# Layer norm statistics of a gated RWKV and expert block: from VectorE's batch norm instructions to summing passes on ScalarE, with the shifts on GpSimd

## The chip, the cores and the metric

The kernel runs on one core of one Trainium2 chip. The metric is the device time of one execution in microseconds (us); of the kernel before there are three runs and one profiled execution. The engines are TensorE (PE, matmuls; PEld is its weight load), VectorE (DVE), ScalarE (ACT), GpSimd (POOL) and SyncE (SP, which issues the DMAs).

## What is computed

The input x has 16 sequences of 128 tokens with 256 channels. Two blocks follow each other, each behind a layer norm over the channels and a gate:

```
x = x + tanh(g_xattn) * wkv(time_decay, time_first, k=layernorm(x), v=ctx)      # an RWKV scan over the 128 tokens
x = x + tanh(g_ffn)   * moe(layernorm(x))                                        # 32 experts, inner width 96, 8 best of them

layernorm(x) = (x - mean(x)) / sqrt(var(x) + 1e-5)
moe: for each expert e:  acc += (silu(x @ Wg[e]) * (x @ Wu[e])) @ Wd[e] * combine[:, e]
```

All 32 experts are computed for every token; the routing weight of most is zero. Float32 operands of the expert matmuls are split into two float16 halves (hi and lo), and each product is three matmuls (hi by hi, lo by hi, hi by lo).

## The kernel before

**Tiling.** The sequences are worked on in 8 pairs (p = 0 to 7) of 256 tokens for norms and scan, and in 4 groups (g = 0 to 3) of 512 tokens, two pairs each, for the experts. The expert weights stand as 24 slices (j); a slice and a group make a unit (n = 24g + j, 96 units). A unit is 6 matmuls into `ps_gate`, 6 into `ps_up` and 6 into `ps_acc`.

**One pair's way to its group.** DVE takes mean and variance of `x_nat` (`dve_stats1`), POOL raises variance + eps to the power -1/2 (`pool_rsqrt`, tile `rs`), DVE multiplies it with -mean (`dve_shift1`, tile `nm`), ACT applies both as scale and bias (`act_norm1`, L246), PE transposes the result (`pe_keys`, L636), ACT takes exp, DVE runs the scan and writes the residual into `xT` (L455). For the second norm PE transposes back (`pe_natural`, L648, into `ps_h`), then come `dve_stats2`, `pool_rsqrt`, `dve_shift2`, `act_norm2` (L265), PE's transposes `pe_normalised` (L656), `act_x_high` (L271) and `dve_x_low` (L459). After the second pair of a group come the router's matmuls (`pe_logits`, L666).

**Opening and loop.** The order on each engine is written by hand; every engine executes its own list in order, and semaphores tie the lists together. Pairs 0 to 3 have their norms (and 0 and 1 their scans) in an opening without expert matmuls, except the second norms of pairs 2 and 3. Then one loop, written once for each engine, runs m from -6 to 95. In step m PE does the gate and up matmuls of unit m + 6 and the down matmuls of unit m; ACT does `act_silu` (L287) of unit m + 6 and `act_high` (L294) of unit m + 1; DVE multiplies, splits and weights. Between these a table of offsets, `pair_at(m, first, second)`, places the work for the coming pairs: the even pair of a group at offset `first`, the odd one at `second`, counted from 24 steps and a lead of 6 before its group. So pair 3's `act_norm2` stands in step 15, pair 5's in step 39, and PE's `pe_normalised` for each one step later:

```
def base(g):
    return NJ * g - 24 - LEAD
if (p := pair_at(m, 12, 21)) is not None:     # ACT
    act_norm2(act, p)
if (p := pair_at(m, 13, 22)) is not None:     # PE, ahead of gate_up(m + LEAD)
    pe_normalised(pe, p)
```

POOL also makes the low halves of the first six weight slices (`pool_weight_low`, L353); in the opening two of them wait on `sums_ready`, which DVE raises ahead of its reciprocals.

Of the kernel before, what the change touches and what calls it, by code (L numbers as in the profile page):

```python
# [6 lines left out]
F16 = mybir.dt.float16  # L7
# [53 lines left out]
def rwkv_moe_kernel(nc, x, xt, ctx, params, gate_wt, weights, out):  # L61
    with ExitStack() as st:
        def sb(name, shape, dt=F32):
            return st.enter_context(nc.sbuf_tensor(name, shape, dt))
# [4 lines left out]
        def sem(name):  # L69
            return st.enter_context(nc.semaphore(name))  # L70
# [22 lines left out]
        ve1, ve2 = sb("ve1", [P, NP, PAIR, 1]), sb("ve2", [P, NP, PAIR, 1])  # L93
        rs1, rs2 = sb("rs1", [P, NP, PAIR, 1]), sb("rs2", [P, NP, PAIR, 1])
        nm1, nm2 = sb("nm1", [P, NP, PAIR, 1]), sb("nm2", [P, NP, PAIR, 1])

        par = sb("par", [P, 8])
        gate_w = sb("gate_w", [P, KH, NE])
# [44 lines left out]
        u_ready, rate_ready, keep_ready = sem("u_ready"), sem("rate_ready"), sem("keep_ready")  # L143
        lam_ready, gates_ready, gate_split = sem("lam_ready"), sem("gates_ready"), sem("gate_split")
        wh_ready, wl_pool, wl_dve = sem("wh_ready"), sem("wl_pool"), sem("wl_dve")
        var1_ready, rs1_ready, nm1_ready, xn1_ready = (sem(n + "1_ready") for n in ("var", "rs", "nm", "xn"))
        var2_ready, rs2_ready, nm2_ready, xn2_ready = (sem(n + "2_ready") for n in ("var", "rs", "nm", "xn"))
        kT_ready, F_ready, x2_ready = sem("kT_ready"), sem("F_ready"), sem("x2_ready")
        nat_ready, xnT_ready, xh_ready, xl_ready = (sem(n + "_ready") for n in ("nat", "xnT", "xh", "xl"))
        lg_ready, below_ready, exp_ready = sem("lg_ready"), sem("below_ready"), sem("exp_ready")  # L150
# [3 lines left out]
        sums_ready, half_done = sem("sums_ready"), sem("half_done")  # L154
        hh_ready, hl_ready, down_done = sem("hh_ready"), sem("hl_ready"), sem("down_done")
        evac_ready, out_done = sem("evac_ready"), sem("out_done")
        dve_step = sem("dve_step")


        def base(g):  # L160
# [72 lines left out]
        def weight_high(act, j):  # L233
# [4 lines left out]
                last = nc.scalar.activation(stage, stage, ACT.Copy, scale=WSCALE)  # L238
            last.then_inc(wh_ready, 1)

        def act_norm1(act, p):
            act.wait_ge(nm1_ready, p + 1)
            if p >= 2:
                act.wait_ge(kT_ready, p - 1)
            for i in range(PAIR):
                last = nc.scalar.activation(xn1[:, p % 2, i, :], x_nat[:, p % XRING, i, :], ACT.Identity,  # L246
                                            bias=nm1[:, p, i, :], scale=rs1[:, p, i, :])
            last.then_inc(xn1_ready, 1)
# [46 lines left out]

        @block.scalar
        def _(act):
            act.dma_start(par[:], params).then_inc(par_loaded, 16)
# [12 lines left out]
            nc.scalar.activation(gate_hi[:], gate_w[:], ACT.Copy, scale=WSCALE).then_inc(gates_ready, 1)  # L311
            act.wait_ge(u_ready, 2)
            act_exp(act, 0)
            act_exp(act, 1)
            for j in range(4):
                weight_high(act, j)
            act_norm2(act, 0)
            act_x_high(act, 0)
            weight_high(act, 4)
            act_norm2(act, 1)  # L320
            act_norm1(act, 2)
            act_x_high(act, 1)
            act_exp(act, 2)
            act_norm1(act, 3)
            weight_high(act, 5)
            for m in range(-LEAD, NU):
                if (g := routed_at(m, 0)) is not None:
                    act_route_exp(act, g)
                if (p := pair_at(m, 1, 8)) is not None and p > 2:
                    act_exp(act, p)  # L330
                if (g := routed_at(m, 3)) is not None:
                    act_comb(act, g)
                if m + LEAD < NU:
                    act_silu(act, m + LEAD)
                if 0 <= m + 1 < NU:
                    act_high(act, m + 1)
                if (p := pair_at(m, -1, 0)) is not None and p > 3:
                    act_norm1(act, p)
                if (p := pair_at(m, 12, 21)) is not None:
                    act_norm2(act, p)  # L340
                if (p := pair_at(m, 13, 22)) is not None:
                    act_x_high(act, p)
                if POOL_LOW <= m + 10 < NJ:
                    weight_high(act, m + 10)


        def pool_rsqrt(pool, ve, rs, p, ready, done):
            pool.wait_ge(ready, p + 1)
            nc.gpsimd.tensor_tensor(rs[:, p], ve[:, p], halfpow[:].unsqueeze(2), ALU.pow).then_inc(done, 1)  # L349

        def pool_weight_low(pool, j):
            pool.wait_ge(wh_ready, j + 1)
# [7 lines left out]

        @block.gpsimd
        def _(pool):
            nc.gpsimd.memset(halfpow[:], -0.5).then_inc(consts_set, 1)
            nc.gpsimd.memset(ident[:], 0.0).then_inc(consts_set, 1)
            pool.wait_ge(consts_set, 2)
# [4 lines left out]
            nc.gpsimd.memset(F[:, 0, :, :, 0:1], 0.0)  # L370
            nc.gpsimd.memset(F[:, 1, :, :, 0:1], 0.0).then_inc(consts_set, 1)
            for p in range(2):
                pool_rsqrt(pool, ve1, rs1, p, var1_ready, rs1_ready)

            pool.wait_ge(sums_ready, 1)
            pool_weight_low(pool, 0)
            pool_weight_low(pool, 1)
            pool_rsqrt(pool, ve2, rs2, 0, var2_ready, rs2_ready)
# [3 lines left out]
            pool_rsqrt(pool, ve1, rs1, 2, var1_ready, rs1_ready)  # L382
            pool_rsqrt(pool, ve2, rs2, 1, var2_ready, rs2_ready)
            pool_rsqrt(pool, ve1, rs1, 3, var1_ready, rs1_ready)
            pool_weight_low(pool, 4)
            pool_weight_low(pool, 5)
            for m in range(-LEAD, NU):
                if (p := pair_at(m, -3, -2)) is not None and p > 3:
                    pool_rsqrt(pool, ve1, rs1, p, var1_ready, rs1_ready)
                if (p := pair_at(m, 10, 19)) is not None:  # L390
                    pool_rsqrt(pool, ve2, rs2, p, var2_ready, rs2_ready)


        def stats(ch, src, st_, mv, p):
# [7 lines left out]
        def dve_stats1(dve, ch, p):  # L402
            dve.wait_ge(x_loaded[p], 16)
            stats(ch, x_nat[:, p % XRING], st1, mv1, p)
            nc.vector.tensor_scalar(ve1[:, p], mv1[:, p, :, 1:2], EPS, None, ALU.add).then_inc(var1_ready, 1)

        def dve_stats2(dve, ch, p):
            dve.wait_ge(nat_ready, p + 1)
            stats(ch, tail_at(p).rearrange("p (s c) -> p s c", c=C), st2, mv2, p)
            nc.vector.tensor_scalar(ve2[:, p], mv2[:, p, :, 1:2], EPS, 1.0 / (XSCALE * XSCALE), ALU.add,  # L410
                                    ALU.mult).then_inc(var2_ready, 1)

        def dve_shift1(dve, p):
            dve.wait_ge(rs1_ready, p + 1)
            nc.vector.scalar_tensor_tensor(nm1[:, p], mv1[:, p, :, 0:1], -1.0, rs1[:, p], ALU.mult,
                                           ALU.mult).then_inc(nm1_ready, 1)

        def dve_shift2(dve, p):
            dve.wait_ge(rs2_ready, p + 1)
            nc.vector.scalar_tensor_tensor(nm2[:, p], mv2[:, p, :, 0:1], -1.0, rs2[:, p], ALU.mult,  # L420
                                           ALU.mult).then_inc(nm2_ready, 1)

        def dve_values(dve, ch, p, kh):
            dve.wait_ge(ctx_loaded[p], 16)
# [99 lines left out]
        def _(dve):  # L524
# [37 lines left out]
            dve_stats2(dve, ch, 0)  # L562
            dve_sums(dve, ch, 1, 0)
            dve_sums(dve, ch, 1, 1)
            dve_shift2(dve, 0)
            dve_inverse(dve, ch, 0, sums_ready)
            dve_inverse(dve, ch, 1)
            dve_mix(dve, ch, 0)
            dve_mix(dve, ch, 1)
            dve_residual(dve, 1)  # L570
            dve_x_low(dve, 0)
            dve_stats1(dve, ch, 2)
            dve_stats2(dve, ch, 1)
            dve_shift1(dve, 2)
            dve_shift2(dve, 1)
            dve_stats1(dve, ch, 3)
            dve_shift1(dve, 3)
            dve_x_low(dve, 1)
            for m in range(-LEAD, NU):
                if m > 0 and m % NJ == 0:  # L580
# [12 lines left out]
                    dve_route_spread(dve, ch, g)  # L593
                if POOL_LOW <= m + 9 < NJ:
                    dve_weight_low(dve, m + 9)
                if (p := pair_at(m, -3, -2)) is not None and p > 3:
                    dve_stats1(dve, ch, p)
                if (p := pair_at(m, -2, -1)) is not None and p > 3:
                    dve_shift1(dve, p)
                if (p := pair_at(m, 11, 20)) is not None:  # L600
                    dve_shift2(dve, p)
                if (p := pair_at(m, 2, 9)) is not None:
                    dve_values(dve, ch, p, 0)
                    dve_values(dve, ch, p, 1)
# [11 lines left out]
                if (p := pair_at(m, 8, 17)) is not None:  # L616
                    dve_mix(dve, ch, 0)
                    dve_mix(dve, ch, 1)
                    dve_residual(dve, p)
                if (p := pair_at(m, 10, 19)) is not None:  # L620
                    dve_stats2(dve, ch, p)
                if 0 <= m + 3 < NU:
                    dve_h(dve, m + 3)
            dve_evacuate(dve, NG - 1)
# [156 lines left out]
```

## Time and profile before

| what | value |
|---|---|
| median of three runs | 437.24 us (436.38 to 437.45) |
| the profiled execution | 437.27 us |
| its span, first to last instruction | 435.5 us |
| PE busy | 396.3 us, 91% |
| DVE busy | 323.2 us, 74% |
| ACT busy | 182.5 us, 42% |
| POOL busy | 26.8 us, 6% |

The 1.8 us between the span and the time of the same execution lie around the first and last instruction. A busy share is an average over stages with different limits; what a stage waits for is read from that stage. Matmuls overlap: a matmul of 512 columns is listed with 0.38 us, and the next one starts 0.216 us later.

### The profile page before, as it was taken

How to read it: one execution, taken by the hardware profiler on the slowest of the kernel's cores; microseconds unless marked ns; L12 is line 12 of the kernel's file. 1: busy time of each engine (PE TensorE's matmuls, PEld its weight loads, DVE VectorE, ACT ScalarE, POOL GpSimd, SP SyncE). 2: the span in 40 equal slices, each digit the busy share in tenths (PEclk: the TensorE clock that was granted, in tenths of full speed). 3: DMA queues.
4: the chain of work that ended last, by engine and by line, in shares of the span. 5: the costliest groups of instructions: out<-in, count | busy, mean ns of one | idle time of the engine just before them, and what ended most of it. 6: DMA issues, size and time to landing. Idle time of an engine off the chain costs nothing.

```text
span 435.5 us, 5334 instructions
## 1 busy us (share of the span) xinstructions
PE 396.3 (91%) x1936; PEld 186.0 (43%) x1936; DVE 323.2 (74%) x613; ACT 182.5 (42%) x310; POOL 26.8 (6%) x33
## 2 busy tenths in 40 slices
PE   1115999999999999999999999999999999999997
PEld 1012444444445444444445444444444444444442
DVE  5995599999977889787767889787756664445556
ACT  5526448364448535243248436243235323332232
POOL 2244000000011000000011000000000000000000
PEclk9999999999999999999999999999999999999999
DMA  7720154332500001000000000000000010000001
GB/s 250 259 73 37 36 177 149 110 96 87 181 2 0 2 1 48 2 0 2 0 1 2 0 17 34 2 0 0 2 0 2 0 49 2 0 2 0 2 0 48
DMA packets 11449, 18.19 MB, mean 42 GB/s; under 512 B 1184, under 2 KB 7328, under 8 KB 11424
## 3 DMA queue, kind: packets, MB, share of 16 engines
q1 hardware_dynamic: 11136, 17.83, 12.5%
q8 instruction: 15, 0.25, 0.2%
q14 instruction: 10, 0.08, 0.1%
q10 hardware_dynamic: 288, 0.04, 0.1%
HBM read 15.77 MB, written 2.10 MB: 41 GB/s over the span
## 4 chain that ended last, share of the span: by engine, by line
PE 73%; DVE 22%; issue 3%; DMA 1%; ACT 0%; POOL 0%; DVEq 0%; ACTq 0%
PE ps_acc L709 24%; PE ps_gate L685 23%; PE ps_up L685 23%; DVE G L446 3%; DVE w_lo L498 3%; DVE hidden L505 3%; DVE G L434 2%; DVE h_lo L358 2%; DVE G L439 2%; DVE st L396 1%; DVE G L450 1%; DVE hidden L512 1%; DMA x_nat<-in_x 1%; PE ps_h L666 1%; DVE F L427 1%
## 5 line engine op out<-in xcount | busy, mean ns | idle before, releaser
L287 ACT ACTIVATE hidden<-ps_gate 128x512 f32<-128x512 f32 x96 | 57.3, 597 | 211.0 <-PE ps_gate L685 210.9
L505 DVE TENSOR_TENSOR hidden<-hidden,ps_up 128x512 f32<-128x512 f32 x96 | 65.8, 686 | 94.7 <-PE ps_up L685 83.3
L709 PE MATMUL ps_acc<-h_hi,w_hi 128*128 128x512 f16 x192 | 72.8, 379 | 2.1 <-DVE h_lo L358 1.1
L685 PE MATMUL ps_up<-xn_hi,w_hi 128*128 128x512 f16 x192 | 73.3, 382 | 0.0
L685 PE MATMUL ps_up<-xn_lo,w_hi 128*128 128x512 f16 x192 | 73.3, 382 | 0.0
L685 PE MATMUL ps_gate<-xn_hi,w_lo 128*128 128x512 f16 x192 | 73.3, 382 | 0.0
L685 PE MATMUL ps_gate<-xn_lo,w_hi 128*128 128x512 f16 x192 | 73.3, 382 | 0.0
L685 PE MATMUL ps_gate<-xn_hi,w_hi 128*128 128x512 f16 x192 | 73.2, 381 | 0.0
L685 PE MATMUL ps_up<-xn_hi,w_lo 128*128 128x512 f16 x192 | 73.1, 381 | 0.0
L709 PE MATMUL ps_acc<-h_lo,w_hi 128*128 128x512 f16 x192 | 72.8, 379 | 0.0
L709 PE MATMUL ps_acc<-h_hi,w_lo 128*128 128x512 f16 x192 | 72.8, 379 | 0.0
L512 DVE TENSOR_TENSOR hidden<-hidden,comb 128x512 f32<-128x512 f32 x96 | 66.0, 688 | 1.3
L358 DVE TENSOR_TENSOR h_lo<-hidden,h_hi 128x512 f16<-128x512 f32 x96 | 65.7, 685 | 0.1
L294 ACT CAST h_hi<-hidden 128x512 f16<-128x512 f32 x96 | 58.5, 610 | 3.4 <-DVE hidden L512 3.4
L349 POOL TENSOR_TENSOR rs<-ve,halfpow 128x2 f32<-128x2 f32 x16 | 15.4, 960 | 277.4 <-DVE ve L410 250.0
L709 PEld LDWEIGHTS ps_acc<-h_hi,w_hi 128*128 128x128 f16 x192 | 18.8, 98 | 27.7 <-DVE h_lo L358 3.8
L685 PEld LDWEIGHTS ps_up<-xn_hi,w_hi 128*128 128x128 f16 x192 | 18.9, 98 | 23.0 <-issue 0.6
L685 PEld LDWEIGHTS ps_up<-xn_hi,w_lo 128*128 128x128 f16 x192 | 18.9, 98 | 23.0 <-issue 0.6
L685 PEld LDWEIGHTS ps_up<-xn_lo,w_hi 128*128 128x128 f16 x192 | 18.9, 98 | 23.0 <-issue 0.6
L685 PEld LDWEIGHTS ps_gate<-xn_hi,w_lo 128*128 128x128 f16 x192 | 18.9, 98 | 23.0 <-issue 0.6
L709 PEld LDWEIGHTS ps_acc<-h_hi,w_lo 128*128 128x128 f16 x192 | 18.8, 98 | 22.7
L446 DVE RECIPROCAL G<-G 128x256 f32<-128x256 f32 x16 | 28.0, 1749 | 0.2
(101 smaller groups left out, 324.9 us busy)
## 6 DMA issues: line engine op xcount, KB each, us to landing
w_stage<-in_weights SPq DMA_DIRECT2D x24, 384.0 KB, 3.1
x_nat<-in_x SPq DMA_DIRECT2D x8, 256.0 KB, 4.1
ctxT<-in_ctx SPq DMA_DIRECT2D x8, 256.0 KB, 5.2
xT<-in_xt SPq DMA_DIRECT2D x8, 256.0 KB, 5.8
out_y<-xT SPq DMA_DIRECT2D x8, 256.0 KB, 2.1
gate_w<-in_gate ACTq DMA_DIRECT2D x1, 32.0 KB, 2.8
par<-in_params ACTq DMA_DIRECT2D x1, 4.0 KB, 2.4
```

The costliest lines, as they stand in the source:

```text
L287: nc.scalar.activation(hidden[:, n % HRING, :], ps_gate[:, n % 2, :], ACT.Silu, scale=GU_UNSCALE).then_inc(silu_ready, 1)
L294: nc.scalar.copy(h_hi[:, n % SRING, :], hidden[:, n % HRING, :]).then_inc(hh_ready, 1)
L349: nc.gpsimd.tensor_tensor(rs[:, p], ve[:, p], halfpow[:].unsqueeze(2), ALU.pow).then_inc(done, 1)
L358: nc.vector.tensor_tensor(h_lo[:, n % SRING, :], hidden[:, n % HRING, :], h_hi[:, n % SRING, :], ALU.subtract).then_inc(hl_ready, 1)
L434: ch.link(nc.vector.tensor_tensor_scan(flat(G[:, kh]), flat(lam[:, kh]), flat(F[:, p % 2, kh]), 0.0, ALU.mult, ALU.add))
L439: ch.link(nc.vector.scalar_tensor_tensor(now, now, c_in[:, kh:kh + 1], F[:, p % 2, kh, :, 1:], ALU.mult, ALU.add))
L446: ch.link(nc.vector.reciprocal(den, den))
L498: nc.vector.scalar_tensor_tensor(w_lo[:, j, :], w_stage[:, j % WRING, :], WSCALE, w_hi[:, j, :], ALU.mult, ALU.subtract).then_inc(wl_dve, 1)
L505: nc.vector.tensor_tensor(h, h, ps_up[:, n % 3, :], ALU.mult).then_inc(prod_ready, 1)
L512: nc.vector.tensor_tensor(h, h, comb[:, n // NJ % 2, :], ALU.mult).then_inc(h_ready, 1)
L685: last = nc.tensor.matmul(acc, w[:, j, col], xx[:, kh, tok], start=(kh == 0 and i == 0), stop=(kh == KH - 1 and i == 2))
L709: last = nc.tensor.matmul(ps_acc[:, m, :], w[:, j, col], h[:, n % SRING, :], start=(j == 0 and i == 0), stop=(j == NJ - 1 and i == 2), ski ...
```

## The change

For pairs 2 to 7 of both norms the mean and variance move from DVE to ACT. ACT sums the 256 channels by an Identity pass with an accumulator output (one for each sequence of the pair), turns the sums into -mean by a small Copy (`less`), and sums the squared deviations by a Square pass whose bias is -mean; the passes' elementwise output goes to a tile that nobody reads. Each of these three stages waits for the one before by ACT's own semaphore `act_step`. POOL then does three instructions in place of one: variance + eps (`ve`), the power (`rs`), and `less` times `rs` (`nm`). Pairs 0 and 1 keep the DVE statistics, with one more small DVE instruction that writes `less`; their `nm` also moves to POOL. DVE's `dve_shift1` and `dve_shift2` and the semaphores between POOL and DVE are gone.

```
+        def act_stats(act, ch, src, p, tot, less, dev, ready):
+            for i in range(PAIR):
+                last = nc.scalar.activation(unread[:, i, :], src[:, i, :], ACT.Identity, accum_out=tot[:, p, i, :])
+            ch.link(last)
+            ch.link(nc.scalar.activation(less[:, p], tot[:, p], ACT.Copy, scale=-1.0 / C))
+            for i in range(PAIR):
+                last = nc.scalar.activation(unread[:, i, :], src[:, i, :], ACT.Square, bias=less[:, p, i, :],
+                                            accum_out=dev[:, p, i, :])
+            ch.link(last)
+            nc.scalar.sem_inc(ready, 1)
...
             for j in range(4):
                 weight_high(act, j)
+            act_stats1(act, ch, 2)
+            act_stats1(act, ch, 3)
             act_norm2(act, 0)
...
+                if (p := pair_at(m, -3, -2)) is not None and p > 3:
+                    act_stats1(act, ch, p)
                 if (p := pair_at(m, -1, 0)) is not None and p > 3:
                     act_norm1(act, p)
+                if (p := pair_at(m, 10, 19)) is not None:
+                    act_stats2(act, ch, p)
                 if (p := pair_at(m, 12, 21)) is not None:
                     act_norm2(act, p)
...
-        def pool_rsqrt(pool, ve, rs, p, ready, done):
+        def pool_rsqrt(pool, ch, p, ve, rs, less, nm, ready, done, dev=None, fold=1.0):
             pool.wait_ge(ready, p + 1)
-            nc.gpsimd.tensor_tensor(rs[:, p], ve[:, p], halfpow[:].unsqueeze(2), ALU.pow).then_inc(done, 1)
+            if dev is not None:
+                ch.link(nc.gpsimd.tensor_scalar(ve[:, p], dev[:, p], C * EPS, fold / C, ALU.add, ALU.mult))
+            ch.link(nc.gpsimd.tensor_tensor(rs[:, p], ve[:, p], halfpow[:].unsqueeze(2), ALU.pow))
+            nc.gpsimd.tensor_tensor(nm[:, p], less[:, p], rs[:, p], ALU.mult).then_inc(done, 1)
...
             dve_x_low(dve, 0)
-            dve_stats1(dve, ch, 2)
             dve_stats2(dve, ch, 1)
-            dve_shift1(dve, 2)
-            dve_shift2(dve, 1)
-            dve_stats1(dve, ch, 3)
-            dve_shift1(dve, 3)
             dve_x_low(dve, 1)
...
-                if (p := pair_at(m, -3, -2)) is not None and p > 3:
-                    dve_stats1(dve, ch, p)
-                if (p := pair_at(m, -2, -1)) is not None and p > 3:
-                    dve_shift1(dve, p)
-                if (p := pair_at(m, 11, 20)) is not None:
-                    dve_shift2(dve, p)
...
-                if (p := pair_at(m, 10, 19)) is not None:
-                    dve_stats2(dve, ch, p)
```

On ACT, loop steps 14 to 16 of the kernel before; `xn2` is pair 3's second norm (`act_norm2`), `xn_hi` its high half:

```order
L287 ACTIVATE hidden<-ps_gate 128x512
L294 CAST h_hi<-hidden 128x512
L287 ACTIVATE hidden<-ps_gate 128x512
L294 CAST h_hi<-hidden 128x512
L265 ACTIVATE xn2<-ps_h,nm2,rs2 128x256 x2
L287 ACTIVATE hidden<-ps_gate 128x512
L294 CAST h_hi<-hidden 128x512
L271 CAST xn_hi<-ps_h 128x2x256
```

The same steps on ACT in the changed kernel:

```order
L310 ACTIVATE hidden<-ps_gate 128x512
L317 CAST h_hi<-hidden 128x512
L310 ACTIVATE hidden<-ps_gate 128x512
L317 CAST h_hi<-hidden 128x512
L247 ACTIVATE unread,tot1<-x_nat 128x256 x2
L249 ACTIVATE less1<-tot1 128x2
L251 ACTIVATE unread,dev1<-x_nat,less1 128x256 x2
L288 ACTIVATE xn2<-ps_h,nm2,rs2 128x256 x2
L310 ACTIVATE hidden<-ps_gate 128x512
L317 CAST h_hi<-hidden 128x512
L247 ACTIVATE unread,tot1<-x_nat 128x256 x2
L249 ACTIVATE less1<-tot1 128x2
```

In step 15 the five instructions of pair 4's first statistics now stand between `act_high` and pair 3's `xn2`; in step 16 pair 5's stand ahead of `xn_hi`. The same happens in steps 39 and 40 with pairs 6, 7 and 5.

On DVE, the end of the opening, from pair 0's `x_low` to the router, before:

```order
L459 TENSOR_TENSOR xn_lo<-ps_up,xn_hi 128x2x256
L396 BN_STATS st1<-x_nat 128x6 x2
L399 BN_AGGR mv1<-st1 128x2 x2
L405 TENSOR_SCALAR ve1<-mv1 128x2
L396 BN_STATS st2<-ps_h 128x6 x2
L399 BN_AGGR mv2<-st2 128x2 x2
L410 TENSOR_SCALAR ve2<-mv2 128x2
L415 SCALAR_TENSOR_TENSOR nm1<-mv1,rs1 128x2
L420 SCALAR_TENSOR_TENSOR nm2<-mv2,rs2 128x2
...
L415 SCALAR_TENSOR_TENSOR nm1<-mv1,rs1 128x2
L459 TENSOR_TENSOR xn_lo<-ps_h,xn_hi 128x2x256
```

The same stretch on DVE in the changed kernel:

```order
L492 TENSOR_TENSOR xn_lo<-ps_up,xn_hi 128x2x256
L437 BN_STATS st2<-ps_h 128x6 x2
L440 BN_AGGR mv2<-st2 128x2 x2
L452 TENSOR_SCALAR less2<-mv2 128x2
L453 TENSOR_SCALAR ve2<-mv2 128x2
L492 TENSOR_TENSOR xn_lo<-ps_h,xn_hi 128x2x256
```

Of what stood between the two `x_low`, pair 1's second statistics are left, with `less2` added; the first statistics of pairs 2 and 3 and all three `nm` have left DVE.

## Rows read from the trace of the kernel before

**Rows 1.** The page: shares of the chain that ended last, by engine.

```profile
PE 73%; DVE 22%; issue 3%; DMA 1%; ACT 0%; POOL 0%; DVEq 0%; ACTq 0%
```

**Rows 2.** PE's waits: tile waited with <- releaser: us in total, times, longest us.

```profile
PE ps_h L648 <- DVE xT L455: 4.1, 2, 3.1
PE ps_h L656 <- ACT xn L265: 3.8, 1, 3.8
PE ps_acc L709 <- DVE h_lo L358: 1.1, 4, 0.4
```

**Rows 3.** Pieces of the chain to 125 us: start us, us, what.

```profile
40.66 2.56 PE ps_gate L685 x6
43.22 2.37 PE ps_up L685 x6
...
51.69 1.29 PE ps_gate L685 x6
```

**Rows 4.** Timeline, end of the opening: start us, us, engine, line, instruction [idle before <-releaser].

```profile
31.77 1.11 PE L648 MATMUL ps_h<-ident,xT 128*128 128x128 f32 x4 [3.10 <-DVE xT L455]
...
33.37 0.76 DVE L396 BATCH_NORM_STATS2 st<-ps_h 128x6 f32<-128x256 f32 x2
...
34.69 0.69 POOL L349 TENSOR_TENSOR rs<-ve,halfpow 128x2 f32<-128x2 f32 x1 [0.45 <-DVE ve L410]
...
35.61 1.02 ACT L265 ACTIVATE xn<-ps_h,nm,rs 128x256 f32<-128x256 f32 x2 [4.85 <-DVE nm L420]
...
37.46 1.64 POOL L353 TENSOR_TENSOR w_lo<-w_stage,w_hi 128x768 f16<-128x768 f32 x1
37.53 1.59 DVE L415 SCALAR_TENSOR_TENSOR nm<-mv,rs 128x2 f32<-128x2 f32 x1 [0.80 <-POOL rs L349]
...
37.84 0.59 ACT L271 CAST xn_hi<-ps_h 128x512 f16<-128x512 f32 x1 [0.23 <-PE ps_h L656]
...
39.04 0.68 DVE L459 TENSOR_TENSOR xn_lo<-ps_h,xn_hi 128x512 f16<-128x512 f32 x1
...
39.86 0.18 PE L666 MATMUL ps_h<-gate_hi,xn_hi 128*128 128x32 f16 x1 [1.08 <-DVE xn_lo L459]
```

**Rows 5.** Timeline of ACT, loop steps 15, 16 and 39.

```profile
124.46 0.61 ACT L294 CAST h_hi<-hidden 128x512 f16<-128x512 f32 x1
124.97 1.03 ACT L265 ACTIVATE xn<-ps_h,nm,rs 128x256 f32<-128x256 f32 x2
128.29 0.60 ACT L287 ACTIVATE hidden<-ps_gate 128x512 f32<-128x512 f32 x1 [2.29 <-PE ps_gate L685]
...
222.52 1.02 ACT L265 ACTIVATE xn<-ps_h,nm,rs 128x256 f32<-128x256 f32 x2
```

**Rows 6.** Timeline of PE, the transposes of the same two pairs.

```profile
126.36 0.60 PE L656 MATMUL ps_h<-ident,xn 128*128 128x128 f32 x4
...
223.91 0.60 PE L656 MATMUL ps_h<-ident,xn 128*128 128x128 f32 x4
```

**Rows 7.** Groups of ACT by shape: line, instruction, count | busy us, mean ns | idle before.

```profile
L246 ACT ACTIVATE xn<-x_nat,nm,rs 128x256 f32<-128x256 f32 x16 | 8.6, 593 | 0.1
...
L256 ACT ACTIVATE F<-ps_h,u_low 128x256 f32<-128x256 f32 x10 | 4.2, 472 | 1.5 <-PE ps_h L636 1.5
```

**Rows 8.** Timeline of ACT, start: `rate`, and `keep`, which waits for `rate`.

```profile
4.03 0.20 ACT L303 ACTIVATE rate<-par 128x2 f32<-128x2 f32 x1 [0.87 <-DMA gate_w<-in_gate]
...
4.27 0.20 ACT L306 ACTIVATE keep<-rate 128x2 f32<-128x2 f32 x1
```

**Rows 9.** Timeline of all engines, start of the opening.

```profile
6.31 0.70 POOL L349 TENSOR_TENSOR rs<-ve,halfpow 128x2 f32<-128x2 f32 x1 [0.42 <-DVE ve L405]
...
6.44 0.15 DVE L415 SCALAR_TENSOR_TENSOR nm<-mv,rs 128x2 f32<-128x2 f32 x1
```

**Rows 10.** Groups of POOL by shape: a memset over 8 columns.

```profile
L369 POOL MEMSET lam<- 128x8 f32 x1 | 0.1, 112 | 0.0
```

**Rows 11.** Timeline of DVE: the first statistics inside the loop.

```profile
84.23 0.76 DVE L396 BATCH_NORM_STATS2 st<-ps_h 128x6 f32<-128x256 f32 x2
```

More of the change, by code:

```diff
@@ L95, in rwkv_moe_kernel @@
         nm1, nm2 = sb("nm1", [P, NP, PAIR, 1]), sb("nm2", [P, NP, PAIR, 1])
+        less1, less2 = sb("less1", [P, NP, PAIR, 1]), sb("less2", [P, NP, PAIR, 1])
+        tot1, tot2 = sb("tot1", [P, NP, PAIR, 1]), sb("tot2", [P, NP, PAIR, 1])
+        dev1, dev2 = sb("dev1", [P, NP, PAIR, 1]), sb("dev2", [P, NP, PAIR, 1])
+        unread = sb("unread", [P, PAIR, C], F16)
         par = sb("par", [P, 8])
@@ L145, in rwkv_moe_kernel @@
         wh_ready, wl_pool, wl_dve = sem("wh_ready"), sem("wl_pool"), sem("wl_dve")
-        var1_ready, rs1_ready, nm1_ready, xn1_ready = (sem(n + "1_ready") for n in ("var", "rs", "nm", "xn"))
-        var2_ready, rs2_ready, nm2_ready, xn2_ready = (sem(n + "2_ready") for n in ("var", "rs", "nm", "xn"))
+        var1_ready, nm1_ready, xn1_ready = (sem(n + "1_ready") for n in ("var", "nm", "xn"))
+        var2_ready, nm2_ready, xn2_ready = (sem(n + "2_ready") for n in ("var", "nm", "xn"))
         kT_ready, F_ready, x2_ready = sem("kT_ready"), sem("F_ready"), sem("x2_ready")
@@ L156, in rwkv_moe_kernel @@
         evac_ready, out_done = sem("evac_ready"), sem("out_done")
-        dve_step = sem("dve_step")
+        dve_step, act_step, pool_step = sem("dve_step"), sem("act_step"), sem("pool_step")
         def base(g):
@@ L239, in weight_high, with act_stats1, act_stats2 @@
             last.then_inc(wh_ready, 1)
+        def act_stats(act, ch, src, p, tot, less, dev, ready):
[8 more added lines that the diff above has]
+            nc.scalar.sem_inc(ready, 1)
+        def act_stats1(act, ch, p):
+            act.wait_ge(x_loaded[p], 16)
+            act_stats(act, ch, x_nat[:, p % XRING], p, tot1, less1, dev1, var1_ready)
+        def act_stats2(act, ch, p):
+            act.wait_ge(nat_ready, p + 1)
+            act_stats(act, ch, tail_at(p).rearrange("p (s c) -> p s c", c=C), p, tot2, less2, dev2, var2_ready)
         def act_norm1(act, p):
@@ L297, in _ @@
         def _(act):
+            ch = Chain(act, act_step)
             act.dma_start(par[:], params).then_inc(par_loaded, 16)
@@ L344, in _, with pool_scale1, pool_scale2 @@
                     weight_high(act, m + 10)
-        def pool_rsqrt(pool, ve, rs, p, ready, done):
+        def pool_rsqrt(pool, ch, p, ve, rs, less, nm, ready, done, dev=None, fold=1.0):
             pool.wait_ge(ready, p + 1)
-            nc.gpsimd.tensor_tensor(rs[:, p], ve[:, p], halfpow[:].unsqueeze(2), ALU.pow).then_inc(done, 1)
+            if dev is not None:
+                ch.link(nc.gpsimd.tensor_scalar(ve[:, p], dev[:, p], C * EPS, fold / C, ALU.add, ALU.mult))
+            ch.link(nc.gpsimd.tensor_tensor(rs[:, p], ve[:, p], halfpow[:].unsqueeze(2), ALU.pow))
+            nc.gpsimd.tensor_tensor(nm[:, p], less[:, p], rs[:, p], ALU.mult).then_inc(done, 1)
+        def pool_scale1(pool, ch, p):
+            pool_rsqrt(pool, ch, p, ve1, rs1, less1, nm1, var1_ready, nm1_ready, dev1 if p > 1 else None)
+        def pool_scale2(pool, ch, p):
+            pool_rsqrt(pool, ch, p, ve2, rs2, less2, nm2, var2_ready, nm2_ready, dev2 if p > 1 else None,
+                       1.0 / (XSCALE * XSCALE))
         def pool_weight_low(pool, j):
@@ L362, in _ @@
         def _(pool):
+            ch = Chain(pool, pool_step)
             nc.gpsimd.memset(halfpow[:], -0.5).then_inc(consts_set, 1)
@@ L372, in _ @@
             for p in range(2):
-                pool_rsqrt(pool, ve1, rs1, p, var1_ready, rs1_ready)
+                pool_scale1(pool, ch, p)
             pool.wait_ge(sums_ready, 1)
@@ L377, in _ @@
             pool_weight_low(pool, 1)
-            pool_rsqrt(pool, ve2, rs2, 0, var2_ready, rs2_ready)
+            pool_scale1(pool, ch, 2)
+            pool_scale1(pool, ch, 3)
+            pool_scale2(pool, ch, 0)
             pool.wait_ge(sums_ready, 2)
@@ L381, in _ @@
             pool_weight_low(pool, 3)
-            pool_rsqrt(pool, ve1, rs1, 2, var1_ready, rs1_ready)
-            pool_rsqrt(pool, ve2, rs2, 1, var2_ready, rs2_ready)
-            pool_rsqrt(pool, ve1, rs1, 3, var1_ready, rs1_ready)
+            pool_scale2(pool, ch, 1)
             pool_weight_low(pool, 4)
@@ L388, in _ @@
                 if (p := pair_at(m, -3, -2)) is not None and p > 3:
-                    pool_rsqrt(pool, ve1, rs1, p, var1_ready, rs1_ready)
+                    pool_scale1(pool, ch, p)
                 if (p := pair_at(m, 10, 19)) is not None:
-                    pool_rsqrt(pool, ve2, rs2, p, var2_ready, rs2_ready)
+                    pool_scale2(pool, ch, p)
         def stats(ch, src, st_, mv, p):
@@ L404, in dve_stats1 @@
             stats(ch, x_nat[:, p % XRING], st1, mv1, p)
+            nc.vector.tensor_scalar(less1[:, p], mv1[:, p, :, 0:1], -1.0, None, ALU.mult)
             nc.vector.tensor_scalar(ve1[:, p], mv1[:, p, :, 1:2], EPS, None, ALU.add).then_inc(var1_ready, 1)
@@ L409, in dve_stats2 @@
             stats(ch, tail_at(p).rearrange("p (s c) -> p s c", c=C), st2, mv2, p)
+            nc.vector.tensor_scalar(less2[:, p], mv2[:, p, :, 0:1], -1.0, None, ALU.mult)
             nc.vector.tensor_scalar(ve2[:, p], mv2[:, p, :, 1:2], EPS, 1.0 / (XSCALE * XSCALE), ALU.add,
                                     ALU.mult).then_inc(var2_ready, 1)
[L413 to L421, printed above, removed]
         def dve_values(dve, ch, p, kh):
@@ L532, in _ @@
             nc.vector.tensor_scalar(u_low[:], u_used[:], 0.0, None, ALU.min).then_inc(u_ready, 1)
-            dve_shift1(dve, 0)
-            dve_shift1(dve, 1)
             dve.wait_ge(consts_set, 3)
@@ L564, in _ @@
             dve_sums(dve, ch, 1, 1)
-            dve_shift2(dve, 0)
             dve_inverse(dve, ch, 0, sums_ready)
```

## The prediction

> **What bounds the kernel now.** I read four views, from coarse to fine. The page's chain comes first: 73% of what ended last is PE and 22% DVE [rows 1]. So most of the time is the matmuls themselves, and DVE counts only where it holds PE up. PE's waits say where that is. The norm's transposes on PE (L656) waited for ACT's pass only once, 3.8 us, and the other transposes (L648) waited for the residual twice, 4.1 us with a longest of 3.1; the down matmuls waited for DVE's `h_lo` for 1.1 us in all [rows 2]. The timeline puts the 3.8 and the 3.1 into the opening, ahead of the first expert matmul. The chain then shows the loop's start: the first six expert matmuls take 2.56 us, the next six 2.37, later ones 1.29 [rows 3]. From there the loop is PE's list with few gaps, and any new gap in it is paid in full.
>
> So the change is judged at two places: where the opening ends (anything that lets the router's matmuls at 39.86 start earlier [rows 4] moves the whole loop), and at each point of the loop where PE waits for something that ACT now does later.
>
> **The end of the opening, before.** Pair 1's second norm is the chain. PE's transposes run from 31.77 to 32.88, but DVE takes the statistics only at 33.37, since pair 2's first statistics stand ahead in its list. POOL's power runs from 34.69 to 35.38, ACT normalises from 35.61, ACT's high half is ready at 37.84 + 0.59 = 38.43, and DVE's `x_low` could follow. It starts at 39.04, because DVE stands in a 1.59 us `nm` that POOL's 1.64 us `w_lo`, begun 0.07 us earlier, keeps from ending. The router's matmuls follow at 39.86 [rows 4].
>
> **The end of the opening, after.** Pair 1's statistics can start when the transposes end, about 0.45 us earlier with a hop between engines; the added `less2` gives 0.1 back. The power then ends at 35.03. The product `nm` follows on POOL, an operation that no row shows there: at least the 0.11 of the 8-column memset [rows 10], at most the 0.70 of the power [rows 9]. I take 0.3 with its semaphore, since a product of two columns is nearer to the memset's work than to a power. ACT starts 0.25 us earlier (0.45 earlier to 0.2 later), and its high half is ready near 38.2. DVE has nothing else to do, so `x_low` starts near 38.25 instead of 39.04: a gain of 0.8 (0.4 to 1.0). At the very start `nm` of pair 0 moves in the same way from 0.15 on DVE to POOL [rows 9], which can delay the first normalising pass by 0 to 0.55; I take 0.1. ACT's new statistics of pairs 2 and 3 stand where ACT waits about 10 us for pair 0's second norm, so they are hidden; without that cover they would cost two blocks of the size worked out next. Opening: **0.7 us gained, between 1.0 gained and 0.1 lost.**
>
> **DVE in the loop.** Ten passes leave DVE, each a pair of statistics of 0.76 us [rows 11] and a few small instructions behind it. The first that it drops stands at 84.23. PE's waits for the residual and for `h_lo` lie earlier, all but one at the very end, so removing work after 84.23 cannot shorten them. I count 0; the most that it could give is 1.0 + 1.1 = 2.1 us [rows 2].
>
> **ACT in the loop.** The second statistics fit: step 15 leaves ACT 2.29 us idle even with the 1.03 us of `xn2` in it [rows 5], and the steps that take them (4, 13, 28 and so on) have no norm pass. The first statistics are another matter. In step 15 ACT's `act_high` starts at 124.46, pair 3's `xn2` follows at 124.97 and ends at 126.00 [rows 5]; PE takes up its transposes at 126.36 without a wait [rows 6]. The margin is 0.36, less a hop of some 0.05: 0.3 us. Step 39 is the same: 222.52 + 1.02 = 223.54 against 223.91 [rows 5, 6]. The change puts the block for pair 4 (in step 39, pair 6) between `act_high` and `xn2`. ACT cannot start it earlier, for its step begins with a `silu` that waits for PE. ACT's idle 2.29 us comes behind `xn2` [rows 5], on the wrong side. PE's next matmuls are queued behind the transposes, so PE stands still for the block less 0.3.
>
> **How long is the block?** Two summing passes, a wait, `less`, a wait, two squaring passes, a wait. No row has an accumulator output. A pass over 256 columns took 0.472 with one pointer operand and 0.593 with two [rows 7]; neighbours overlap by 0.10 (0.61 us from 124.46, the next at 124.97 [rows 5]); a two-column ACT instruction took 0.20 and a wait for ACT's own result 0.04 [rows 8]. The squares have one pointer operand, the sums may have none and be another 0.12 shorter (0.593 - 0.472). If the accumulators are free, the sums take 2 x 0.35 - 0.10 = 0.60, the squares 2 x 0.472 - 0.10 = 0.84, and the block 0.60 + 0.20 + 0.84 + 3 x 0.04 = **1.8**. If each pass is as slow as 0.593, overlaps nothing and needs another 0.20 to hand out its sum, it is 4 x 0.80 + 0.20 + 0.12 = **3.5**. I take the lower sum plus one two-column instruction of 0.20 for each of four accumulators, the row that handing out two numbers is nearest to: **2.6**.
>
> Each stall is then 2.3 us (1.5 to 3.2), and there are two: **4.6 lost (3.0 to 6.4)**.
>
> The Trainium skill prices passes on its page "ScalarE: Activation LUTs", in "What ACT_TABLE_LOAD costs": 186 ns and 0.833 ns a column with immediates, 93 more for each pointer, neighbours overlapping by 93. By that a block without accumulators would be near 1.9 us, an estimate, and the time 439.8; the trace agrees on the pointer pass (0.472 against its 0.493), and the page gives the accumulator no price. Its "Rules for kernel authors" puts adds on VectorE, which speaks against this change, but for throughput, of which ACT has enough here.
>
> In step 16 pair 5's block stands ahead of `xn_hi`. That pushes pair 3's `x_low` back by 2.6 us, but the router's matmuls need it only two steps of 3.9 us later, so nothing waits. POOL's two further instructions per pair have two steps of room.
>
> **The sum.** The profiled execution took 437.27, which is the median of the runs (437.24) within 0.03, so the sum is made on it: 437.27 - 0.7 + 4.6 = **441.2 us**. The bounds give 437.27 - 1.0 + 3.0 = 439.3 and 437.27 + 0.1 + 6.4 = 443.8.
>
> **Rivals.** *PE is slow after each stall.* The first expert matmuls ran at about half the later pace (2.56 us for 6 x 512 columns is 1.2 columns a nanosecond, the lower of TensorE's two clock levels [rows 3]), behind an opening in which PE worked only in short stretches. If 2.3 us of standing still brought that back, each stall would cost a further (2.56 - 1.29) + (2.37 - 1.29) = 2.35: 445.9. Against it, PE's waits in the loop, up to 1.0 us now (4.1 - 3.1 [rows 2]), have been followed by full pace; no run here shows a gap of 2.3 us yet. Chance 0.04.
>
> *POOL's small instructions block DVE in the opening.* Between about 19 and 24 us POOL now runs six of them beside DVE's scan of pair 1, which is the chain there. If DVE stood still for two powers and four small ones, that is 2 x 0.70 + 4 x 0.11 = 1.8 at least and 4.2 at most; at 2.3 the time is 443.5. For it speaks `nm` held 1.59 us by `w_lo` [rows 4]; against it, `nm` at 6.44, which took 0.15 in the middle of a power on POOL [rows 9]. The skill's page "SBUF — State Buffer", "Who interferes with whom", has the second of two such instructions fully blocked until the first ends: the trace agrees for `w_lo` and not for the power. Chance 0.05.
>
> *The block is short: no change.* It is the same place, step 15. The kernel comes within 0.3% (1.3 us, about what a measurement of it can tell) if both stalls together are under 2.0, that is for a block under 1.3 us. That asks that the passes run as one stream, each starting 0.10 before the last ends, with free accumulators and `less` and the waits hidden: 2 x 0.25 + 2 x 0.37 = 1.25, and the time 437.27 - 0.7 + 1.9 = 438.5. The three waits that the change puts between the passes speak against it. Chance 0.08.
>
> *DVE's relief counts.* If the 2.1 us of PE's waits went and the block were no longer than 0.7, the time would be 437.27 - 0.7 - 2.1 + 0.8 = 435.3: faster. The place of those waits ahead of 84.23 speaks against it. Chance 0.04.
>
> **How the numbers follow.** The forecast keeps 0.79. Slower takes it with the first two rivals: 0.88; same 0.08; faster 0.04. The range runs from 438.8 to 444.0, a little beyond both bounds; it leaves out the last two rivals below and the slow PE above, 0.16, under 2 in 10.
>
> **What would show it.** Right: PE's waits list L656 behind ACT's `xn` three times instead of once, the two new ones near 127 and 225 us, 1.5 to 3.2 us each; ACT's statistics stand directly ahead of `xn2` there; the router's first matmul starts near 39.2; matmuls after each stall go on at 1.29 a group. Wrong: L656 without waits in the loop (then the block is short, or ACT is ahead); PE's start later than 39.9 (then POOL or the first pass costs more); groups of over 2 us behind a stall; or new waits at the router near 135, where `xn_hi` comes later.

## The result and the profile after

The changed kernel took 441.6 us, the median of six runs (439.61 to 443.16); the kernel before took 436.79 beside it (436.04 to 437.45). The ratio is 1.0104, 95% interval 1.0073 to 1.0134: slower, by about 1%. The profiled execution took 439.88 with a span of 438.1, so it lies among the quickest of the six; that matters below.

The page of the changed kernel: each engine's busy time, and the chain that ended last.

```profile
PE 394.8 (90%) x1936; PEld 185.3 (42%) x1936; DVE 308.4 (70%) x541; ACT 207.1 (47%) x418; POOL 32.9 (8%) x61
PE 79%; DVE 14%; ACT 3%; issue 2%; DMA 1%; POOL 0%; DVEq 0%; ACTq 0%
```

DVE lost 15 us of work, ACT gained 25. ACT now has 3% of the chain where it had 0 [rows 1]. PE's waits say where (after the change `pe_normalised` is L673, `pe_natural` L665, the combine weights' transposes L693):

```profile
PE ps_h L673 <- ACT xn L288: 7.4, 3, 3.5
PE ps_h L665 <- DVE xT L488: 4.3, 2, 3.2
...
PE ps_h L693 <- DVE c L526: 1.4, 1, 1.4
PE ps_acc L726 <- DVE h_lo L398: 1.1, 4, 0.4
```

The transposes behind `xn2` waited once before and wait three times now [rows 2]; 7.4 less the opening's 3.5 leaves 1.96 for each of two new waits. The other rows of [rows 2] have hardly moved. One wait near the start of the loop grew from 0.3 to 1.4: L693, behind DVE's `c`.

ACT's and PE's timelines in loop step 15, the place of [rows 5, 6]:

```profile
122.67 0.61 ACT L317 CAST h_hi<-hidden 128x512 f16<-128x512 f32 x1
123.18 0.42 ACT L247 ACTIVATE unread<-x_nat 128x256 f16<-128x256 f32 x1
123.50 0.19 ACT L247 ACTIVATION_READ_ACCUMULATOR unread<-x_nat 128x1 f32 x1
123.59 0.40 ACT L247 ACTIVATE unread<-x_nat 128x256 f16<-128x256 f32 x1
...
124.11 0.20 ACT L249 ACTIVATE less<-tot 128x2 f32<-128x2 f32 x1
124.35 0.51 ACT L251 ACTIVATE unread<-x_nat,less 128x256 f16<-128x256 f32 x1
...
125.26 0.19 ACT L251 ACTIVATION_READ_ACCUMULATOR unread<-x_nat,less 128x1 f32 x1
125.62 1.02 ACT L288 ACTIVATE xn<-ps_h,nm,rs 128x256 f32<-128x256 f32 x2 [0.17 <-ACT unread L251]
123.27 0.38 PE L726 MATMUL ps_acc<-h_hi,w_hi 128*128 128x512 f16 x1
...
126.69 0.66 PE L673 MATMUL ps_h<-ident,xn 128*128 128x128 f32 x4 [1.96 <-ACT xn L288]
```

The block stands between `h_hi` and `xn2`. From its first sum to `xn2` it takes 125.62 - 123.18 = 2.44 us, and PE's transposes stand still for it. They start 3.42 us after the start of the six matmuls ahead of them (126.69 - 123.27), where without a wait 1.295 lie between two groups (6 x 0.216): 2.13 lost. At 226.43 the same row stands with the same 1.96.

The opening, all engines (compare [rows 4]), with the first expert matmuls (39.71 to 41.28 is six of them):

```profile
20.58 1.23 DVE L467 TENSOR_TENSOR_SCAN G<-lam,F 128x516 f32<-128x516 f32 x1
20.71 1.09 POOL L382 TENSOR_TENSOR nm<-less,rs 128x2 f32<-128x2 f32 x1
...
26.41 1.02 ACT L288 ACTIVATE xn<-ps_up,nm,rs 128x256 f32<-128x256 f32 x2 [5.05 <-POOL nm L382]
...
32.99 0.76 DVE L437 BATCH_NORM_STATS2 st<-ps_h 128x6 f32<-128x256 f32 x2 [0.61 <-PE ps_h L665]
...
34.39 0.69 POOL L381 TENSOR_TENSOR rs<-ve,halfpow 128x2 f32<-128x2 f32 x1 [4.69 <-DVE ve L453]
35.16 0.19 POOL L382 TENSOR_TENSOR nm<-less,rs 128x2 f32<-128x2 f32 x1
35.30 1.64 POOL L393 TENSOR_TENSOR w_lo<-w_stage,w_hi 128x768 f16<-128x768 f32 x1
35.38 1.02 ACT L288 ACTIVATE xn<-ps_h,nm,rs 128x256 f32<-128x256 f32 x2 [4.69 <-POOL nm L382]
...
38.23 0.69 DVE L492 TENSOR_TENSOR xn_lo<-ps_h,xn_hi 128x512 f16<-128x512 f32 x1 [3.92 <-ACT xn_hi L294]
39.07 0.18 PE L683 MATMUL ps_h<-gate_hi,xn_hi 128*128 128x32 f16 x1 [0.52 <-DVE xn_lo L492]
...
39.71 0.59 PE L702 MATMUL ps_gate<-xn_hi,w_hi 128*128 128x512 f16 x1
...
41.28 0.38 PE L702 MATMUL ps_up<-xn_hi,w_hi 128*128 128x512 f16 x1
...
49.35 0.66 PE L693 MATMUL ps_h<-ident,c 128*128 128x128 f32 x4 [1.44 <-DVE c L526]
```

The router starts at 39.07 instead of 39.86, 0.79 earlier. Then something that was not forecast: the first six expert matmuls take 1.57 and the next ones 1.29, where before two groups took 2.56 and 2.37 [rows 3]. PE gets so far ahead that it has to wait for `c` at 49.35; even so these transposes start 1.68 earlier than in the kernel before, where their row is:

```profile
51.03 0.66 PE L676 MATMUL ps_h<-ident,c 128*128 128x128 f32 x4 [0.28 <-DVE c L493]
```

From there the two profiles differ by the two stalls alone: 437.27 - 1.68 + 2 x 2.13 = 439.85, and 439.88 was measured.

So the profiled execution is accounted for, but the median is 1.7 us above it. The mean granted clock of PE was 1.000 in the executions of 439.61 and 439.88, and 0.992 to 0.996 in the four from 441.59 to 443.16. What these four lost no row of this profile shows, and the experiments had to find it.

### The profile page after: what moved, and what is told of

Its sections match the earlier page's. It is cut to its first block, busy times and chain, and to the rows that moved or that the text cites. A ratio compares the mean times of both kernels' runs of the same rounds, so it can differ in the third digit from the quotient of the medians.

```text
span 438.1 us, 5409 instructions
## 1 busy us (share of the span) xinstructions
PE 394.8 (90%) x1936; PEld 185.3 (42%) x1936; DVE 308.4 (70%) x541; ACT 207.1 (47%) x418; POOL 32.9 (8%) x61
## 4 chain that ended last, share of the span: by engine, by line
PE 79%; DVE 14%; ACT 3%; issue 2%; DMA 1%; POOL 0%; DVEq 0%; ACTq 0%
PE ps_acc L726 26%; PE ps_gate L702 25%; PE ps_up L702 25%; DVE G L479 2%; DVE G L467 2%; DVE G L472 2%; DVE hidden L538 2%; DVE w_lo L531 1%; DVE h_lo L398 1%; PE ps_h L673 1%; PE ps_h L665 1%; DMA x_nat<-in_x 1%; DVE st L437 1%; DVE G L483 1%; ACT unread L251 1%
## 5 line engine op out<-in xcount | busy, mean ns | idle before, releaser
L726 PEld LDWEIGHTS ps_acc<-h_lo,w_hi 128*128 128x128 f16 x192 | 18.8, 98 | 21.5
```

What stands on the lines that cost most here:

```text
L726: last = nc.tensor.matmul(ps_acc[:, m, :], w[:, j, col], h[:, n % SRING, :], start=(j == 0 and i == 0), stop=(j == NJ - 1 and i == 2), ski ...
```

## The experiments

Eight runs were made in two groups of four, each beside the kernel before, which took 436.67 in the first group (435.99 to 437.58, 17 runs) and 436.57 in the second (436.15 to 437.06, 7 runs). The theory was that the block ahead of `xn2` costs its length twice. The main rivals were that something else of the change costs it (POOL's instructions, the rest of the loop), and that PE's pace falls behind the gaps.

### The block by itself, and longer

`e2_block_alone` puts only the five ACT calls into the kernel before, in steps 15 and 39; their results are used by nobody. `e3_block_twice` has that call twice, `e6_block_longer` has the two row sums once more at the end of the block.

```
+                if (p := pair_at(m, -3, -2)) is not None and p > 3 and p % 2 == 0:
+                    act_block(act, ch, p)
                 if (p := pair_at(m, -1, 0)) is not None and p > 3:
                     act_norm1(act, p)
```

> The kernel before plus ACT's five instructions of first statistics in front of the second norm in steps 15 and 39 alone; their results are used by nothing, and all else is as before. Theory 1: PE's L656 waits twice more, 2.0 us each, and the time rises by 4.2 us to 441 in runs whose granted clock stays at 0.999. Clock rival: some runs have a clock of 0.991 to 0.996 and are another 2 to 4.5 us slower. Rival (the order is innocent): 437.

> The same with the block standing twice in steps 15 and 39. Theory 1 alone: the gaps grow by one block of 2.4 us to 4.4 us each, and the time is 446. Clock rival: PE loses pace behind each of the two gaps in every run; groups of six matmuls behind them take about 2.56 us instead of 1.29 for a few us, the clock is 0.990 or lower, and the time is 449 to 451.

> The kernel before with the block of five ACT instructions, lengthened by two more row sums (0.9 to 1.0 us by the rows of the first group of runs), ahead of act_norm2 in steps 15 and 39 alone; the results of the block are used by nobody. Each gap in PE's row should lose 2.9 to 3.0 us, halfway between the block alone (1.99 lost each, 441.2, clock 1.0) and the block twice (4.3 lost each, clock 0.988). Theory A (a gap costs only its own length): 436.7 + 5.9 = 442.6, clock 1.0. Theory B (behind a long enough gap the granted clock falls for some groups, 2.3 us each): 446 to 448 with a clock of 0.990 to 0.995 if a gap of 3 us is long enough in both places, 444 to 445 if in one or in some executions.

The block alone took 441.18 (440.06 to 441.51, 4 runs), ratio 1.0097 (1.0080 to 1.0114); the longer one 446.0 (444.91 to 446.24), 1.0212 (1.0197 to 1.0228); the double one 450.08 (449.36 to 450.32), 1.0303 (1.0288 to 1.0317). PE's timeline of the block alone, the first of the two new waits:

```profile
128.37 0.66 PE L675 MATMUL ps_h<-ident,xn 128*128 128x128 f32 x4 [1.82 <-ACT xn L281]
...
131.46 0.38 PE L728 MATMUL ps_acc<-h_hi,w_hi 128*128 128x512 f16 x1
```

The same of the longer block:

```profile
129.23 0.66 PE L678 MATMUL ps_h<-ident,xn 128*128 128x128 f32 x4 [2.76 <-ACT xn L284]
```

And of the double one, both waits:

```profile
130.42 1.12 PE L676 MATMUL ps_h<-ident,xn 128*128 128x128 f32 x4 [4.12 <-ACT xn L281]
...
135.06 0.38 PE L729 MATMUL ps_acc<-h_hi,w_hi 128*128 128x512 f16 x1
...
233.88 1.11 PE L676 MATMUL ps_h<-ident,xn 128*128 128x128 f32 x4 [4.12 <-ACT xn L281]
...
239.69 0.38 PE L729 MATMUL ps_acc<-h_hi,w_hi 128*128 128x512 f16 x1
```

From start to start the gaps lose 1.99, 2.92 and 4.28 us. Two of them are 4.0, 5.8 and 8.6, but the kernels are 4.5, 9.4 and 13.4 slower. So the block by itself makes most of the loss, with nothing of POOL, DVE or the opening changed. Past it lies a second cost, 0.5 for the short gap, 3.6 and 4.8 for the longer ones. For the longer ones it goes with the granted clock: 1.000 in all four executions of the block alone, 0.991 to 0.996 of the longer, 0.988 to 0.989 of the double. In the double one's profile, two windows (us, PE busy and instructions, granted clock, DMA share, GB/s) that begin near the gaps' ends:

```profile
130.00:140.00 10.00, 9.58 (x39) 0.83 0.01 2
233.00:243.00 10.00, 9.12 (x32) 0.68 0.00 0
```

A window at 0.83 has spent 3.4 of its 10 us at the lower of the two levels (1.2 instead of 2.4 GHz), one at 0.68 has spent 6.4; a part of that lies within the gap, where PE has nothing to lose. What was lost is read from the start times above: the transposes and the twelve matmuls behind them take 131.46 - 128.37 = 3.09 us in the block alone, at full clock, and 135.06 - 130.42 = 4.64 and 239.69 - 233.88 = 5.81 in the double one. That is 1.55 and 2.72 more, 4.3 of the 4.8.

The 0.5 of the block alone belongs to the loop's start and not to the gaps. Its profiled execution (441.40) starts the loop as slowly as the profiled one of before: `c`'s transposes are at 51.05 against 51.03, and 437.27 + 2 x 1.99 = 441.25. Less 3.98, its four executions lie between 436.08 and 437.53, all within the range of the kernel before.

### The changed kernel again

`e5_changed_again` and `e8_changed_third` are the changed kernel without an edit, to find what its slower executions do.

> The changed kernel once more, nothing altered, beside the others of this group. Two waits of pe_normalised's transposes on xn, in a start-to-start of 3.4 us in place of 1.295, in every execution: theory A (a gap costs only its own length) gives 439.6 to 440.0 in every execution, at a granted clock of 1.0. Theory B (in some executions the granted clock falls behind a gap of this length) gives executions of two kinds: those at 1.0 near 439.8, and those at a clock of 0.992 to 0.996 at 441.6 to 443.2; a profile of the second kind would show, behind one or both gaps, a group of eight matmuls of 2.3 to 2.5 us in place of 1.29.

> The changed kernel a further time, at the end of the group, for a second trace of it: expectations as of its first run in this group. Theory A: 439.6 to 440.0 at a clock of 1.0 in every execution. Theory B: executions at 0.992 to 0.996 and 441.6 to 443.2 among them.

The first took 441.43 (439.76 to 441.74, 4 runs), ratio 1.0115 (1.0098 to 1.0132), the second 441.44 (441.34 to 441.61, 4 runs), 1.0113 (1.0098 to 1.0128). With the runs of the result that makes 14 executions: three at a clock of 1.000, from 439.61 to 439.88; ten at 0.995 or 0.996, from 441.34 to 441.83; one at 0.992, 443.16. The profile of the first is one of the three. The profile of the second took 441.34, and its PE row shows what happened; first the windows, as above, behind its two gaps:

```profile
126.00:136.00 10.00, 9.55 (x68) 1.00 0.01 2
226.00:236.00 10.00, 9.81 (x40) 0.83 0.01 2
```

Behind the first the clock is full, behind the second it is not. PE's timeline there:

```profile
226.19 0.66 PE L673 MATMUL ps_h<-ident,xn 128*128 128x128 f32 x4 [1.96 <-ACT xn L288]
...
227.33 0.43 PE L702 MATMUL ps_gate<-xn_hi,w_hi 128*128 128x512 f16 x1
227.55 0.63 PE L702 MATMUL ps_gate<-xn_lo,w_hi 128*128 128x512 f16 x1
227.98 0.63 PE L702 MATMUL ps_gate<-xn_hi,w_lo 128*128 128x512 f16 x1
...
230.54 0.58 PE L702 MATMUL ps_up<-xn_hi,w_lo 128*128 128x512 f16 x1
230.96 0.38 PE L726 MATMUL ps_acc<-h_hi,w_hi 128*128 128x512 f16 x1
```

Read the start times: 0.22 apart up to 227.55, then 0.43 apart for eight matmuls, then 0.21 again from 230.96. 230.96 - 227.55 = 3.41 us at the lower level instead of 8 x 0.216 = 1.73, so 1.7 are lost, which is the distance of the two kinds of execution. The wait ahead is the same 1.96 as in the profile at full clock: whether a gap of this length brings the clock down differs from execution to execution, and by the mean clocks it mostly does behind one of the two. The rival that PE's pace falls is so shown in the changed kernel itself, beside the stall and not in its place.

### The block behind the norm

`e1_norm_first` is the changed kernel with one step of ACT's loop moved: the first statistics come behind `act_x_high` instead of ahead of the norms.

```
-                if (p := pair_at(m, -3, -2)) is not None and p > 3:
-                    act_stats1(act, ch, p)
                 if (p := pair_at(m, -1, 0)) is not None and p > 3:
                     act_norm1(act, p)
...
                     act_x_high(act, p)
+                if (p := pair_at(m, -3, -2)) is not None and p > 3:
+                    act_stats1(act, ch, p)
```

> The changed kernel with the first statistics of pairs 4 to 7 moved on ACT behind the second norm and the high half of the same step. Theory 1 (the block ahead of xn2 holds PE up, 2.1 us in step 15 and in step 39): PE's transposes L673 wait once, in the opening, and no longer in the loop; the time falls by 4.2 us or more, to 435 (434.3 to 436.5), under the kernel before, since the earlier start of the router stays. Rival (ACT's added 25 us or POOL's added instructions cost the time wherever they stand): it stays at 439 to 442. Rival on the clock (the spread of the changed kernel's runs, granted clock 1.0 to 0.992, comes from PE losing pace behind those two gaps): with the gaps gone every run has a clock of 0.998 or more and the runs lie within 1.5 us.

It took 435.48 (435.44 to 435.73, 8 runs), ratio 0.9972 (0.9962 to 0.9983), at a clock of 0.999 to 1.000 in every execution. ACT in step 15, then PE's transposes:

```profile
122.62 0.61 ACT L317 CAST h_hi<-hidden 128x512 f16<-128x512 f32 x1
123.13 1.02 ACT L288 ACTIVATE xn<-ps_h,nm,rs 128x256 f32<-128x256 f32 x2
124.04 0.42 ACT L247 ACTIVATE unread<-x_nat 128x256 f16<-128x256 f32 x1
...
126.12 0.19 ACT L251 ACTIVATION_READ_ACCUMULATOR unread<-x_nat,less 128x1 f32 x1
126.48 0.60 ACT L310 ACTIVATE hidden<-ps_gate 128x512 f32<-128x512 f32 x1 [0.17 <-PE ps_gate L702]
124.52 0.60 PE L673 MATMUL ps_h<-ident,xn 128*128 128x128 f32 x4
```

The same block now lies in the idle time that stood on the wrong side of `xn2`: `xn2` follows `h_hi` directly, PE's transposes have no wait, and the next `silu` still has 0.17 of idle ahead of it. All of the change's loss was this one place in ACT's list. This version beats the changed kernel by 6 us and the one before by 1.2.

### The opening and the loop apart

`e4_opening_only` is the changed kernel with the loop's statistics back on DVE; `e7_loop_only` is the kernel before with the loop's statistics alone on ACT and their shifts on POOL.

```
 e4_opening_only, ACT and DVE in the loop (the same for the first statistics):
-                if (p := pair_at(m, 10, 19)) is not None:
-                    act_stats2(act, ch, p)
...
+                if (p := pair_at(m, 10, 19)) is not None:
+                    dve_stats2(dve, ch, p)
 e7_loop_only, against the kernel before (the same for the second statistics):
+                if (p := pair_at(m, -3, -2)) is not None and p > 3:
+                    act_stats1(act, ch, p)
                 if (p := pair_at(m, -1, 0)) is not None and p > 3:
                     act_norm1(act, p)
...
-                if (p := pair_at(m, -3, -2)) is not None and p > 3:
-                    dve_stats1(dve, ch, p)
-                if (p := pair_at(m, -2, -1)) is not None and p > 3:
-                    dve_shift1(dve, p)
```

> The changed kernel with the loop's statistics back on DVE; the opening (pairs 2 and 3 by ACT, all shifts on POOL) is as changed. Theory: the router's matmuls start at 39.1 instead of 39.9 and the time is 0.7 to 1.9 us under the kernel before, 435 to 436.3. If PE's early full pace in the changed kernel's profile (first slow group 1.57 us instead of 2.56 and 2.37) belongs to the opening's new order, this profile shows it too and the gain is nearer 1.9; if it was that execution's luck, the groups are again slow for some 5 us and the gain is 0.7. Rival (the opening gives nothing): 437.

> The kernel before with the statistics of the loop alone on ACT and their powers and shifts on POOL (first norm of pairs 4 to 7, second of pairs 2 to 7); the opening stays as in the kernel before. If opening and collision are independent terms, it is the kernel before plus two stalls of 2.0 to 2.1 us, less 0.2 to 0.3 of DVE's relief: 440.7 (440.3 to 441.2) at a clock of 1.0. The rival that the relief of DVE in the loop pays back more: under 440. The rival that the changed opening gives nothing lasting: the same as the changed kernel beside it, within 0.3 us. The router's first matmul should start at 39.8 to 39.9 as before.

The opening alone took 435.76 (435.52 to 435.86, 10 runs), ratio 0.9976 (0.9967 to 0.9986). Its router starts at 38.79. The loop alone took 442.27 (441.9 to 443.19, 4 runs), 1.0135 (1.0120 to 1.0150), with the router at 39.62 and the same two waits of 1.96. Its forecast of 440.7, at most 441.2, was too low, in the main because it left out the clock: three of its four executions were at 0.995 or 0.996, and in its profile the fall, again 1.7 us, came behind the first gap. The one execution at 1.000 took 441.9, still over the forecast; it has no trace, so what it lost besides stays open. With that left open the two terms add up: the opening gives 0.9, the loop costs 5.7, and together they make the 4.8 or 4.9 measured for the whole change.

## Why the prediction came out right

The forecast was slower at 441.2, between 438.8 and 444.0. Place and sign were right for the reasons given; that the number came so near is luck. On the profiled execution of before the stalls were 0.3 us shorter and the opening gave 1.0 more than forecast, while the usual execution lost 1.7 to the clock, which the sum put at nothing: together 0.4 too low.

**The stalls: right, a little too long.** Place, count and cause are as forecast, shown by the block alone and by its move behind the norm. The margin of 0.3 was right: 2.44 - 0.3 = 2.1, measured 2.13. The block was put at 2.6 and took 2.44: the accumulator output does cost a second instruction for each pass, as was chosen between the bounds, of 0.19 instead of 0.20, and it overlaps its neighbours by about 0.1. The sums without a pointer operand took 0.41, not the 0.35 taken from [rows 7]. Two stalls are 4.26 instead of 4.6. The Trainium skill's price on "ScalarE: Activation LUTs", "What ACT_TABLE_LOAD costs", gives an estimate of 0.40 for a sum and 0.49 for a square; the trace agrees (0.41 and 0.50).

**The opening: right in kind, too small.** The router's start moved by 0.79 against 0.7, through the links named: statistics at 32.99, `nm` on POOL 0.19 (0.3 was taken), `x_low` at 38.23. ACT's new statistics there were hidden, as forecast: ACT still waits 5.05 us for pair 0's `nm` behind them (26.41), and no wait came at the router near 135. The gain in time was larger, since PE reached its later pace sooner: 1.68 against the profiled execution of before, 0.9 (opening alone) against its median. From the router's first matmul to `c`'s transposes it is 10.28 or 10.29 us in all five profiles with the changed opening. With the opening of before it is 11.06 to 11.38 in four profiles and 10.03 in that of the loop alone, whose slow start is shorter. The kernel before has some of this spread itself: its runs reach from 435.99 to 437.58, and the profiled 437.27 was one of its longer executions.

**PE slow after each stall: mis-sized in its chance, and the step that failed.** It was given 0.04, because waits up to 1.0 us had been followed by full pace. A gap of 2.13 us brought the lower clock in 11 of 14 executions of the changed kernel. Its price was put at 2.35 behind each stall; it is 1.7 (8 matmuls at 0.43 instead of 0.216), in ten of the eleven behind one stall by their mean clock (two of the fourteen executions have a trace at 1.000, one at 0.996). One of the prediction's own signs of being wrong, groups of over 2 us behind a stall, stands in the profile of 441.34. With the 1.7 the sum for the usual execution is 439.85 + 1.7 = 441.5, and the median was 441.6. The rival's 445.9 is not what came, but a third of its loss is in the median, and the opening's unforeseen gain hides it.

**POOL against DVE in the opening: refuted here.** It was POOL that stood still: `nm` took 1.09 from 20.71 on and ended with DVE's scan (20.58 + 1.23), which itself took its usual 1.23. The Trainium skill's "SBUF — State Buffer", "Who interferes with whom", has the second of two such instructions blocked until the first ends; this row agrees.

**DVE in the loop: 0 was nearly right.** From the transposes of `c` to those of pair 3's residual near 112 the changed kernel takes 112.42 - 49.35 = 63.07, the one with the loop's statistics on DVE 112.27 - 49.08 = 63.19: 0.1 us of relief. The medians of `e1_norm_first` and `e4_opening_only` are 0.3 apart with overlapping ranges; whether the rest is DVE's relief stays open.

**The block is short, or nothing changes: refuted** by the block's rows, 2.44 us where this asked for under 1.3.

**A reading that was too narrow.** The view of [rows 2] lists PE's waits by tile, and the prediction read those into `ps_h` alone. In the same view L656 waits once more in the opening, 6.3 us into `ps_up` for pair 0, and L648 once more, 10.3. In the loop the count stands, so neither the sum nor the signs change.

## What to carry to other kernels

Before work moves to an idle engine, look at which side of the urgent instruction its idle time lies: ACT was idle more than half of the time, but the 2.4 us of the block ahead of `xn2` were nearly all paid (2.13) and the same block behind it was free. Price a new gap on PE with the clock as well as with its length, and read the granted clock of every execution: one profile can show the kind that lost nothing. Ask of each part of a change alone what it gives; here a gain of 0.9 and a loss of 5.7 lay in one diff.

## What the runs showed of the hardware

- An ACT pass with an accumulator output is two instructions: the pass (0.41 for a sum over 256 columns, 0.50 for a square with a pointer bias) and an ACTIVATION_READ_ACCUMULATOR of about 0.19, which starts about 0.1 before the pass ends.
- A gap of 2.13 us in a stream of matmuls that ran at full clock was followed, behind one of two such gaps in most executions, by 3.4 us at the lower of the two levels. That did not begin with the first matmul behind the gap (226.68) but some 0.9 us later (227.55). Behind the second gap of 4.28 it began within the gap: the granted clock is 0.50 from 233 to 234, and PE's first instruction starts at 233.88. Gaps that lost 1.99 had no lower clock in four executions, gaps of 2.92 and 4.28 had one in all eight. That the 0.14 us between 1.99 and 2.13 make the difference is not shown, since the two kernels differ in more than that.
- At the start of the loop matmuls of the kernel before ran at about half pace [rows 3]: two groups of six in its profile, one in that of the loop alone, four matmuls in that of the opening alone, and hardly any in the changed kernel's, whose router starts earlier. The granted clock of the view is 1.00 there, so it is not shown that this is the same as the fall behind a gap, as the prediction took it. What sets the length of this slow start was not settled.
